# Splitting the first half's layer norm in two, and moving the second half's in the last layer

### Which function is being tuned?

```python
xn = _layernorm(x)                      # U's input
xa = _layernorm(xn) * gamma + beta      # attention's input
q, k, v = heads(xa @ Wq), heads(xa @ Wk), heads(xa @ Wv)
alpha = sigmoid(heads(xa @ Wa + ba));  k = k / norm(k)
S = alpha * S + k v^T;  o = S q         # scan over the tokens
h = silu((xn @ w1.T) * s1) * ((xn @ w2.T) * s2)      # U, 4096 wide
h = gelu((h @ h1.T) * hs1);  h = gelu((h @ h2.T) * hs2)
x = x + xn + o @ Wo + (h @ w3.T) * s3
```

### What does the change do?

In the first half the layer norm's loop makes only xn (U's input): statistics, scaling, transposes and the copy to xn, all copies on VectorE. U's first six units take three blocks with the first 512 tokens and then with the second; three of them run inside the loop, once four tiles of xn are evicted. The second normalisation, its transposes and its eviction to xn2 go into slots 3 to 11, so the attention's pieces begin at slot 11 in place of 2. The U weight loads start when x tiles 3, 5 and 7 have landed, and the constants are set in another order. In the first half's last layer the second half's layer norm comes one step earlier, its LN_BACK sits at other places, and the sums of the next pair's weights (`sums_ahead`) come after the addition into Z in place of before it; the loads of x and of the residual go out earlier, with the residual's tiles in other places.

```diff
+U_UNIT = [(i, ti) for ti in range(NTT) for i in range(3)]
+U_UNIT += [(i, ti) for i in range(3, NHC) for ti in range(NTT)]
+U_DONE = [max(k for k, u in enumerate(U_UNIT) if u[0] == i) + 1 for i in range(NHC)]
+EARLY = 3
+X2_AT = 3
-A_AT = (2, 4, 22, 24)
-K_AT = (6, 8, 26, 28)
-Q_AT = (10, 12, 30, 32)
-V_AT = 14
+A_AT = (11, 13, 23, 25)
+K_AT = (15, 17, 27, 29)
+Q_AT = (19, 21, 31, 33)
+V_AT = (11, 12, 13, 14, 15, 16, 17, 22)
-SC_AT = 38
+SC_AT = 39
-LN_STATS, LN_SCALE, LN_TURN, LN_BACK, LN_EVERY = 2, 3, 4, 5, 3
+LN_STATS, LN_SCALE, LN_TURN, LN_BACK, LN_EVERY = 1, 2, 3, 4, 3
...
-                sp.wait_ge(pe_w, N_STEP * (N_P * h + LAYER_OFF[2] - 1) + AFTER_P3)
+                sp.wait_ge(pe_w, N_STEP * (N_P * h + LAYER_OFF[2] - 1) + AFTER_P5)
                 next_x(0)
                 next_x(1)
                 load_res(0)
+                sp.wait_ge(pe_w, N_STEP * (N_P * h + LAYER_OFF[2] - 1) + AFTER_P3)
+                next_x(2)
                 load_res(1)
-                next_x(2)
                 next_x(3)
...
             def load_u(h, i):
-                k = N_U * h + 2 * i
                 if i >= 3:
-                    gp.wait_ge(pe_u, k - 4)
+                    gp.wait_ge(pe_u, N_U * h + U_DONE[i - 3])
...
-            load_u(0, 0)
...
+            gp.wait_ge(x_ld[3], 16)
+            load_u(0, 0)
+            gp.wait_ge(x_ld[5], 16)
             load_u(0, 1)
+            gp.wait_ge(x_ld[7], 16)
             load_u(0, 2)
...
             def ln():                      # TensorE
-                for tt in range(NT128):
-                    if tt >= 3:
-                        wait_xn_evicted(pe, tt - 3)
-                        wait_xn2_evicted(pe, tt - 3)
-                    turn_tile(tt)
+                for tt in range(4):
+                    turn_xn(tt)
+
+                pe.wait_ge(ve_xe, 4)
+                gate_and_value(0, 0)
+                turn_xn(4)
+                turn_xn(5)
+                gate_and_value(0, 1)
+                turn_xn(6)
+                gate_and_value(0, 2)
+                turn_xn(7)
...
-                for k in range(SLOTS):
+                for k in range(0 if h else EARLY, SLOTS):
                     gate_and_value(h, k)
+                    if h == 0 and 0 <= k - X2_AT < NT128:
+                        turn_x2(k - X2_AT)
...
             def ln():                      # VectorE
                 ln_stats(0)
                 ln_stats(1)
-                ve.wait_ge(vec_ld, 16)
                 for tt in range(NT128):
                     ln_scale(tt)
                     if tt + 2 < NT128:
                         ln_stats(tt + 2)
-                    if tt:
-                        back(tt - 1)
-                back(NT128 - 1)
+                    xn_back(tt)
+                    if tt == NT128 - EARLY:
+                        ve.wait_ge(vec_ld, 16)
+                    if tt >= NT128 - EARLY:
+                        gated(0, tt - NT128 + EARLY)
...
                         ln_ahead(h, st, 7 * c + 4)
+                        ln_ahead(h, st, 7 * c + 5)
                         if last:
                             act_sum(h, st + 1, "T2", 2)
                             act_sum(h, st + 1, "T2", 3)
-                        elif g + 1 < N_P * (h + 1):
+                        elif st < 2 < N_P * (h + 1):
                             sums_ahead(g + 1)
...
-                        ln_ahead(h, st, 7 * c + 5)
+                        ln_ahead(h, st, 7 * c + 6)
+                        if st == 2 and g + 1 < N_P * (h + 1):
+                            sums_ahead(g + 1)
```

More of the change, by code:

```diff
@@ L115 @@
                 G_INDEX[_name, _p, _k - _at[_p]] = len(G_INDEX)
-    if 0 <= _k - V_AT < NT128:
-        G_INDEX["v", _k - V_AT] = len(G_INDEX)
+    for _t in range(NT128):
+        if _k == V_AT[_t]:
+            G_INDEX["v", _t] = len(G_INDEX)
     for _p in range(NIC):
@@ L177, in build_program @@
         ac_rs = sem("ac_rs")
+        ac_r2 = sem("ac_r2")
         ve_sc = sem("ve_sc")
@@ L182, in build_program @@
         ve_xe = sem("ve_xe")
-        ac_xe = sem("ac_xe")
-        ve_x2 = sem("ve_x2")
         ac_x2 = sem("ac_x2")
@@ L255, in build_program @@
         stats = [sb(f"stats{i}", [128, 12], F32) for i in range(3)]
-        mvcol = [sb(f"mvcol{i}", [128, 8], F32) for i in range(3)]
+        mvcol = [sb(f"mvcol{i}", [128, 8], F32) for i in range(NT128)]
         cc = sb("cc", [128, 2], F32)
@@ L284, in build_program @@
         x_tm = [sb(f"xin{i}", [128, D], F32) for i in range(8)]
+        top = region_at[0] + NKC * 512
+        x_tm += [sb(f"xin{8 + i}", [128, D], F32) for i in range(2)]
         top = region_at[10]
-        x_tm += [sb(f"xin{8 + i}", [128, D], F32) for i in range(2)]
-        xn_tile = [sb(f"xn_tile{i}", [128, D], BF16) for i in range(2)]
+        xn_tile = [sb(f"xn_tile{i}", [128, D], BF16) for i in range(8)]
+        top = region_at[10] + NKC * 512
+        xn_tile += [sb(f"xn_tile{8 + i}", [128, D], BF16) for i in range(2)]
         ln2_tile = [sb(f"ln2_tile{i}", [128, D], BF16) for i in range(2)]
@@ L313, in build_program @@
         top = region_at[0]
-        res_t = [sb(f"res_t{i}", [128, 512], F32) for i in range(8)]
+        res_t = [sb(f"res_t{i}", [128, 512], F32) for i in range(4)]
+        top = region_at[10]
+        res_t += [sb(f"res_t{4 + i}", [128, 512], F32) for i in range(4)]
         with ExitStack() as c:
-            pT_xn = [ps(f"pT_xn{i}", [128, 1024], BF16, c) for i in range(3)]
-            pT_x2 = [ps(f"pT_x2{i}", [128, 1024], BF16, c) for i in range(3)]
+            pT_xn, pT_x2 = [], []
+            for i in range(2):
+                ps(f"gapd{i}", [128, 512], F32, c)
+                pT_xn.append(ps(f"pT_xn{i}", [128, 1024], BF16, c))
+                ps(f"gape{i}", [128, 512], F32, c)
+                pT_x2.append(ps(f"pT_x2{i}", [128, 1024], BF16, c))
         with ExitStack() as c:
@@ L361, in tile_cols, with xn_tl, ln2_tl @@
             return t[:, :].rearrange("q (c t) -> q c t", t=TH)[:, :, tt * 128:(tt + 1) * 128]
[L365 to L379, removed]
         def x_tile(g):
             return x_tm[g][:, :] if g < NT128 else x_tm[NT128 + g % 2][:, :]
+        def xn_tl(g):
+            return xn_tile[g][:, :] if g < NT128 else xn_tile[NT128 + g % 2][:, :]
+        def ln2_tl(g):
+            return xn_tile[g][:, :] if g < NT128 else ln2_tile[g % 2][:, :]
         def ln_bank(g):
-            return g % 3 if g < NT128 else 3
+            return g % 2 if g < NT128 else 2
         def ln_tile_at(h, st, n, step):
@@ L515, in load_weights @@
                              ).then_inc(w_ld[slot(g, j)], 16)
-            load_u(0, 0)
-            done(gp.memset(zeros64[:, :], 0.0))
             done(gp.memset(cc[:, 0:1], LN_EPS))
@@ L521, in gpsimd_program @@
             done(gp.memset(ident_b[:, :], 0.0))
+            done(gp.affine_select(out=ident_b[:, :], in_=ident_b[:, :], compare_op=ALU.not_equal,
+                                  fill=1.0, base=0, pattern=[[-1, 128]], channel_multiplier=1))
+            done(gp.memset(zeros64[:, :], 0.0))
             done(gp.memset(mask2[:, :], 1.0))
@@ L525, in gpsimd_program @@
                 done(gp.memset(S_bf[p][:, :], 0.0))
-            done(gp.affine_select(out=ident_b[:, :], in_=ident_b[:, :], compare_op=ALU.not_equal,
-                                  fill=1.0, base=0, pattern=[[-1, 128]], channel_multiplier=1))
             done(gp.affine_select(out=mask2[:, :], in_=mask2[:, :], compare_op=ALU.is_ge,
@@ L550, in gpsimd_program @@
                         name, p = PROJ[j - 2]
-                        if 2 * i - 4 == {"a": A_AT, "k": K_AT, "q": Q_AT}[name][p] + 2:
+                        if 2 * i - 4 <= {"a": A_AT, "k": K_AT, "q": Q_AT}[name][p] + 2 < 2 * i - 2:
                             load_proj(h, j)
-                    if 2 * i - 4 == V_AT + NT128:
+                    if 2 * i - 4 <= V_AT[-1] + 1 < 2 * i - 2:
                         gp.wait_ge(pe_pj, N_G * h + G_INDEX["v", NT128 - 1] + 1)
@@ L566, in tensor_program, with turn_xn, turn_x2 @@
         def tensor_program(pe):
-            def turn_tile(g):
-                b = ln_bank(g)
-                pe.wait_ge(ve_ln, g + 1)
[L570 to L574, removed]
-            def ln():
-                for tt in range(NT128):
-                    if tt >= 3:
-                        wait_xn_evicted(pe, tt - 3)
-                        wait_xn2_evicted(pe, tt - 3)
-                    turn_tile(tt)
+            def turn_xn(g):
+                pe.wait_ge(ve_sc, g + 1)
+                if g >= NT128:
+                    pe.wait_ge(ve_xe, g)
+                elif g >= 2:
+                    pe.wait_ge(ve_xe, g - 1)
+                for dc in range(NDC):
+                    op = pe.transpose(pT_xn[ln_bank(g)][:, dc * 128:(dc + 1) * 128],
+                                      xn_tl(g)[:, dc * 128:(dc + 1) * 128], ident_b[:, :])
+                op.then_inc(pe_tx, 1)
+            def turn_x2(g):
```

(148 more changed lines are left out.)

### Where does the old version spend its time?

How to read it: one execution, slowest core, us unless ns; L and a number is a source line. 1 busy time by engine, 2 the same in 40 slices (tenths; PEclk the granted TensorE clock), 3 DMA queues, 4 the chain that set the end, 5 groups by cost and what they waited for, 6 DMA issues and landing times.

```text
span 2424.5 us, 30907 instructions; the slowest of 8 cores (2421.4 to 2424.5 us)
## 1 busy us (share of the span) xinstructions
PE 2377.0 (98%) x11472; PEld 1093.6 (45%) x11472; DVE 878.7 (36%) x1173; ACT 647.7 (27%) x1010; POOL 237.9 (10%) x462
## 2 busy tenths in 40 slices
PE   4999999999999999999899999999999999999998
PEld 3444444444444444444444444444444444444443
DVE  5324752222234222226543257422222522222253
ACT  4846212111111111112356552111111111111110
POOL 1111100000000000000011111000000000000000
PEclk9999999999999999999999999999999999999999
DMA  6444674554545555557874548654545454545476
GB/s 131 70 75 83 115 155 87 87 87 87 87 87 87 87 87 87 87 88 133 181 129 69 83 75 151 124 91 82 93 85 90 85 90 86 90 85 90 85 135 132
DMA packets 84960, 239.06 MB, mean 99 GB/s; under 512 B 9424, under 2 KB 9552, under 8 KB 84304
## 3 DMA queue, kind: packets, MB, share of 16 engines
q0 software_dynamic: 63936, 195.06, 48.3%
q1 hardware_dynamic: 20880, 42.03, 6.9%
HBM read 415.32 MB, written 16.78 MB: 178 GB/s over the span
## 4 chain that ended last, share of the span: by engine, by line
PE 96%; DMA 2%; DVE 1%; issue 1%; ACT 0%; SPq 0%; DVEq 0%; ACTq 0%; POOLq 0%
PE pX L722 40%; PE pZ L722 20%; PE pu L601 18%; PE pY L722 10%; PE pG L626 3%; PE pG L635 1%; DMA ring<-w3t 1%; DMA xin<-x 1%; PE pH L715 1%; PE pG L715 1%; DVE xn L829 0%; DVE xn_tile L814 0%; PE pT_xn L572 0%; PE pH L690 0%; PE pH L699 0%
## 5 line engine op out<-in xcount | busy, mean ns | idle before, releaser
L722 PE MATMUL pX<-region,ring 128*128 128x512 bf16 x4608 | 1031.1, 379 | 0.0
L722 PEld LDWEIGHTS pX<-region,ring 128*128 128x128 bf16 x4608 | 451.0, 98 | 543.3 <-issue 1.0
L722 PE MATMUL pZ<-region,ring 128*128 128x512 bf16 x2304 | 521.5, 379 | 0.0
L722 PEld LDWEIGHTS pZ<-region,ring 128*128 128x128 bf16 x2304 | 225.6, 98 | 271.6 <-issue 0.8
L1026 DVE TENSOR_TENSOR ring<-ring,ring 128x2048 bf16<-128x2048 bf16 x72 | 88.2, 1226 | 595.8 <-PE pY L722 595.8
L722 PE MATMUL pY<-region,ring 128*128 128x512 bf16 x1152 | 260.4, 379 | 0.0
L601 PE MATMUL pu<-xn,w1b 128*128 128x512 bf16 x1024 | 243.8, 381 | 2.5 <-DVE xn L829 2.5
L601 PE MATMUL pu<-xn,w2b 128*128 128x512 bf16 x1024 | 242.3, 379 | 0.0
L1011 DVE TENSOR_TENSOR ring<-ring,ring 128x2048 bf16<-128x2048 bf16 x72 | 88.2, 1225 | 390.6 <-PE pX L722 390.6
L947 DVE SCALAR_TENSOR_TENSOR region<-pu,cv,save 128x512 bf16<-128x512 f32 x128 | 96.0, 750 | 302.6 <-ACT save L1199 171.0
L722 PEld LDWEIGHTS pY<-region,ring 128*128 128x128 bf16 x1152 | 112.7, 98 | 135.7
(11 more groups left out here) (110 smaller groups left out, 1344.1 us busy)
## 6 DMA issues: line engine op xcount, KB each, us to landing
ring<-h1t POOLq DMA_DIRECT2D x128, 512.0 KB, 6.5
ring<-h2t POOLq DMA_DIRECT2D x128, 512.0 KB, 6.3
w1b<-w1t POOLq DMA_DIRECT2D x64, 256.0 KB, 4.9
w2b<-w2t POOLq DMA_DIRECT2D x64, 256.0 KB, 5.8
ring<-w3t POOLq DMA_DIRECT2D x32, 512.0 KB, 9.9
xin<-x SPq DMA_DIRECT2D x16, 512.0 KB, 8.7
xf_t<-xf SPq DMA_DIRECT2D x32, 256.0 KB, 9.6
res<-xf_t SPq DMA_DIRECT2D x32, 256.0 KB, 9.4
```

Of the source, the lines that this page charges most:

```text
L722: op = pe.matmul(bank[:, :], w[:, kc * 128:(kc + 1) * 128], region[b][:, kc * 512:(kc + 1) * 512], start=(start and kc == 0), stop=True, s ...
```

### How long did it take before?

| | before |
|---|---|
| device time, undisturbed run | 2429.09 us |
| profiled execution, its own time | 2426.01 us |
| span of its slowest core | 2424.5 us |
| PE busy | 2377.0 us (98%) |
| DVE busy | 878.7 us (36%) |
| ACT busy | 647.7 us (27%) |
| DMA, mean | 99 GB/s |

### Did it help?

The edit saved 0.72% of the run time.

| | before | after |
|---|---|---|
| median of all runs | 2427.97 us | 2410.68 us |
| median of the undisturbed runs | 2427.52 us | 2409.63 us |
| profiled execution, span of its slowest core | 2424.5 us | 2408.4 us |

The ratio is 0.9928 (95% interval 0.9917 to 0.9939): faster by 0.7%, 17.5 us, where 21 us were forecast. Runs in which one die showed a lower clock are left out of the ratio, of the second row and of every time and ratio in the experiments.

What follows compares the result with a forecast made beforehand. TensorE sets the end, busy 2,377 of 2,424.5 us, so only about 47 us of idle time can be won. Sum: 2,429 - 14 (head) - 7 (last layer) = 2,408 us, 0.9% less; range 2,397 to 2,422 us.

Steps and rivals of the forecast that it cites:

- the head: Before the first layer product: TensorE's idle time shrinks by 18 to 21 us, 5 us given back, net 13 to 15 us.
- the first half's last layer: TensorE's waits for the second half's layer norm tiles: 7 us won of 8.1 us waits and about 2 us lower clock.
- when VectorE begins: Head: x loads no longer share DMA engines with U's weights, so VectorE begins at about 6 us.
- the early start of U: Head: four xn tiles near 22 us instead of 46; U's first three units done near 38 to 41, before near 59.
- the 12 us that I gave the three units: Head: U's first three units take 12 us on TensorE from a cold clock.
- What was taken back: Slots: eight transposes of the attention's input, at most 0.61 us each, 5 us; ScalarE's 2.88 us eviction plus Silu still fits.
- The way to slower that I named: U's late weights stall the first ten units 2 to 3 us each; sums make the last layer wait on VectorE: 2,440 us.

Runs made afterwards that it cites:

- the split alone: Changed kernel with U's first three weight blocks loaded at once and all eight xn tiles made before U's first unit; 2417.53 us, ratio 0.9960 to before.

### Why was the prediction right, and what of it missed?

I predicted 2,408 us, 0.9% less; measured was 0.7% less, 17.5 us (ratio 0.9928). The forecast rested on two places where TensorE is idle, the head and the first half's last layer, and that is where the time came from: by the medians of the eight cores 10.8 us lie ahead of the first layer product, 5.8 between it and the second half's first U product, and none behind (1181.4 and 1181.5 us from there to the end). Both were forecast too large, 13 to 15 and 7 us.

**The main cause: in the head, VectorE's work per tile and the landing of x both got shorter, and neither helps much without the other.** A two-by-two of runs shows it, by the start of the first layer product (351.4 us in the kernel before, median of the cores). With only the loads changed, x first and U's weights behind it, it came 2.6 us earlier (kernel 2424.35 us): VectorE, which still made both normalisations, needed 8.2 us for two tiles, and tiles landed before it asked. With only the split, and the weights loaded at once as before, it came 3.1 us earlier: VectorE could have made a tile every 2.8 us, but on one core waited 7.2 us for x tiles behind the first. With both, and U started after all eight tiles, it came 8.8 us earlier, some 3 us more than the two parts add up to (the two runs with the split also have the last layer changed, which lies behind this moment). An x tile took 16.5 us from issue to landing before and 15.6 us with the split alone, 9.8 us with the loads alone and 10.1 us with both (medians of the eight tiles, one core). The slower of two feeders sets the pace, so shortening one alone shows only the other.

**A step with the wrong cause: when VectorE begins.** I had the x loads, no longer sharing with U's weights, let VectorE begin at about 6 us. It began at 4.6 to 6.4 us on the eight cores, but with the weights loaded at once the changed kernel begins no later, at 4.6 to 5.9 us. In the kernel before it was not x that it waited for:

```profile
7.27 0.70 DVE L804 BATCH_NORM_STATS2 stats<-xin 128x6 f32<-128x512 f32 x1 [7.27 <-POOL e L531]
```

That is the last of GpSimd's constants, at 7.27 or 7.28 us on every core. The changed kernel puts VectorE's wait for them behind the loop, which the diff does not show; with the loads alone changed the constants are only set earlier, and VectorE begins at 5.6 to 6.3 us. So 1.5 us of earlier start are in the run with the loads alone, and 2.1 us in those with the split and with both (medians). What this start is worth by itself at the first layer product was not measured; the 2.6 and the 3.1 us contain it, so what the loads or the split give by themselves is rather less.

**The mis-sized step: that the early start of U would bring in what it saves.** I let the first three units end near 38 to 41 us against 59, 16 to 19 us behind the moment when four tiles stand. Four tiles stood even earlier than I said, near 20.3 us instead of 22. But the point behind the three units came at 43.2 us against 58.8, 15.6 us won in place of 18 to 21: from U's start to there it took 22.7 us, in which TensorE waits 1.77, 2.67 and 1.16 us. The engines each keep their order, and I had placed units and transposes on TensorE without asking who waits behind them: VectorE stood 4.98 us because the fifth tile's transposes were behind unit 0, then 3.14 us for a Silu that ScalarE kept behind the last tile's statistics and a 1.28 us table load, and TensorE 2.67 us for a tile that VectorE scaled behind its gating. With all eight tiles made first, U started 11.5 us later and the first layer product only 2.0 us later. So the early start, the most visible part of the change, is worth 2 us.

**A cost I had left out of that sum: the clock falls a second time.** The first unit's first eight matmuls took 3.57 us instead of 1.89, as in the kernel before, and that was in the 12 us that I gave the three units. But behind the wait of 2.67 us, after eight transposes that still took 0.61 us, eight matmuls of unit 2 took 3.50 us (weight loads 0.43 us apart): the lower level of the clock, 1.2 GHz, with 0.52 of full speed granted from 36.3 to 39.6 us. That is 1.6 us. The Trainium skill (TensorE: Matmul & The Clock Gate, Part 1, the HAM clock gate) says that the half rate is the default and that activity lifts it; by that rule an early start with gaps can pay the warm-up more than once, and the trace agrees.

**What was taken back was smaller than I said.** Eight transposes of the attention's input inside the slots cost 0.45 us each, 3.6 us, against the 5 us that I took as a bound, and ScalarE's evictions of 2.9 us did fit the slots: TensorE's slots with them are 3.90 us apart. Net, the head gave 10.8 us (12.1 on the cores of the two profiles) against 13 to 15; my own terms, 18 to 21 less 5, make 13 to 16. The earlier fourth tile and the smaller cost in the slots hid 3 us of the miss, and that was luck.

**The last layer: the mechanism was right, the size 5.8 us against 7.** With its old order and the head split the kernel took 2415.34 us, against 2409.63 with both, so it is a saving of its own. TensorE's waits there, nearly all for layer norm tiles, fall from 8.3 to 4.0 us (medians of the cores' sums), and what the lower clock adds to the two transposes and the product behind them (4.35 us at full clock) from about 3.0 to 1.7 us: together 5.6 of the 5.8 us. I had counted 7 of some 10 us as won; of the 11.3 that were there, half were. I named the weight sums that stood ahead of the layer norm and waited for w3's weights. With the sums alone back at their old place this stretch is longer by 2.5 us of the 5.8 (one run), and the waits sum to 5.5 us. The layer norm's steps coming one earlier, together with the earlier loads, are 1.5 us more by difference (887.9 against 886.4 us). The other 1.8 us, between the kernel before and the one with the head changed alone (889.7 against 887.9, waits of 8.3 against 6.8 us), were not taken apart; that run shared the changed kernel's buffers and its earlier start of the transposes, which wait there for the first scaling and no longer for the second, and which of them counts stays open. The cores of one execution differ by more than these parts, so their sizes are rough. What the change did not remove is that x tiles of the second half land late: on the profile's core VectorE waits 9.26 and 6.80 us for two of them, and TensorE 2.23 and 2.16 us behind it.

The way to slower that I named hardly showed. Its first half was U's weights coming late into the first ten units: behind slot 3 no wait of TensorE for such a load is in the changed kernel's trace. Of its second half, the last layer waiting for the sums of weights, there is one wait of 0.53 us, on three of the eight cores.

### What carries over to other kernels?

Where a stage is fed by a load and by an engine at nearly the same pace, change both or expect little: here 2.6 and 3.1 us alone, 8.8 together. Work started early on an engine that also serves its own suppliers is not all won time (U's first product 11.5 us earlier brought 2.0 us); write down, for each engine in order, what stands behind the early work, and count the waits and the clock that they cost. Of several savings in one change, measure each by its own moment in the trace, on all cores: the whole moved by 0.7%, while single moments in the head moved by 2 to 24 us and could be told apart.

### What did the runs show of the hardware?

The x loads and U's weight loads come from two queues and share the DMA engines, 89 to 90% busy in the first 20 us either way. With the weights issued at once in the changed kernel, the statistics of the third x tile started at 13.98 us on one core; with x first, at 10.21 us on the same core. An x tile took 16.5 us from issue to landing before and 8.9 us after (medians of the eight tiles, on the cores of the two profiles). The Trainium skill (DMA: Bandwidth & Descriptors, Queues, rings and completion order) says that each DMA engine takes the queues that have work in turn, packet by packet; the trace agrees in that the later-needed loads held up the earlier-needed ones, and issuing them later let x land sooner.

TensorE's clock did not fall at every gap, and the length of the gap does not sort the cases. In the last layer, on different cores of the kernel before, the product of 16 matmuls behind a wait of 2.64 us and the transposes took 3.62 us, its time at full clock, and the one behind a wait of 2.30 us took 4.79 us. On different cores of the changed kernel it took 3.62 us behind a wait of 2.23 us and 5.00 us behind one of 2.46 us. Behind the waits of 3.02 and 5.07 us before, the transposes themselves took 1.01 us instead of 0.61.

A part of the last layer's saving is clock that was kept. Counting waits of over 1 us for layer norm tiles, the clock fell behind 14 of 16 of them on the eight cores before and behind 7 of 9 after. On the cores of the two profiles the two transposes behind such a wait and the product after them took 5.79 and 5.88 us before and, at the first of the two waits after, 4.55 us; granted were 0.93 in the 50 us around the waits before (1150 to 1200 us) and 1.00 around those after (1150 to 1210 us). The core of the profile after is the only one of its eight on which the clock did not fall there.
